# A wait for landed gathers on GpSimd, at every second subgroup of an edge attention

## What was changed

At every second subgroup (an even place in its group, the very first subgroup left out), and after the two waits that are there already, GpSimd waits on two more semaphores: until all four gathers of the subgroup before have landed, and until those of the one before that have. Each wait is followed by an increment of a semaphore that nobody waits for. The gathers themselves, their order and their buffers are unchanged.

```diff
@@ attention, block.gpsimd, step(s, g, j)
                 if sub(s):
                     (s + 1).count(pool, index_ready, held)
                     (s - (RG - 1)).count(pool, msg_done, held)
+                    if j % 2 == 0 and (s.k is not None or s.c):
+                        for back in (1, 2):
+                            old = s - back
+                            turn = (old.c // RG + 1) * 16 * GC
+                            pool.wait_ge(gathered[(j - back) % RG], turn if s.k is None else s.k * (PAIR // RG * 16 * GC) + turn)
+                            pool.sem_inc(held, 1)
                     for c in range(GC):
                         nc.gpsimd.indirect_dma_start(rows_kv[:, j, c, :], None, v.kv,
                                                      bass.IndirectOffsetOnAxis(index[:, j, c:c + 1], 0)).then_inc(gathered[j], 16)
```

## The computation

```python
Q = (x @ Wq + bq).reshape(n, H, DH)
K = (x @ Wk + bk).reshape(n, H, DH)
V = (x @ Wv + bv).reshape(n, H, DH)
score = jnp.sum(K[src] * Q[dst], axis=-1) / np.sqrt(DH)
score = jnp.exp(jnp.clip(score, -5.0, 5.0))
wV = jax.ops.segment_sum(V[src] * score[..., None], dst, num_segments=n)
z = jax.ops.segment_sum(score, dst, num_segments=n)
attn = (wV / (z[..., None] + 0.001)).reshape(n, D)
h = layer_norm(x + attn, gamma1, beta1)
h = h + jax.nn.relu(layer_norm(h, gamma2, beta2) @ Wo + bo)
```

## Where the time went without the edit

| what | before |
|---|---|
| median of 3 runs | 2470.93 us (2470.51 to 2473.3) |
| the profiled execution: time, span | 2469.3 us, 2467.2 us |
| busy, share of the span: TensorE, VectorE, ScalarE, GpSimd | 69%, 62%, 38%, 43% |
| first and last start of a gather in the attention | 1365.9 us, 2429.5 us |
| DMA busy share, 1350 to 2430 us | 0.44, at 134 GB/s |

### One profiled run, no edit

One profiled execution on the slowest core, in us unless ns is written; L12 is line 12 of the kernel. 1 busy time (PEld: TensorE's weight loads), 2 busy tenths in 40 slices (PEclk: granted clock), 3 DMA queues, 4 the chain that ended last, 5 costly groups with the idle time before them and its releaser, 6 DMA issues. The chain is left out here.

```text
span 2467.2 us, 48245 instructions
## 1 busy us (share of the span) xinstructions
PE 1690.5 (69%) x10046; PEld 1094.0 (44%) x10046; DVE 1533.0 (62%) x4662; ACT 943.9 (38%) x2812; POOL 1057.1 (43%) x1355
## 2 busy tenths in 40 slices
PE   1666666479988799999887355656555555655563
PEld 0111111146644465666554355555555554554553
DVE  8888888533355464333355467666666666666664
ACT  3888888433255443222111022222222222222223
POOL 3000000222244342100111677777777777777773
PEclk9999999999999899999999676676676767777666
DMA  1000000110111111011122544444444444444441
GB/s 71 0 0 0 0 0 0 35 38 25 31 38 43 47 56 44 28 33 30 37 81 86 171 120 136 135 135 134 134 135 135 135 133 135 134 134 135 131 123 51
DMA packets 149014, 189.14 MB, mean 77 GB/s; under 512 B 25812, under 2 KB 117333, under 8 KB 148949
## 3 DMA queue, kind: packets, MB, share of 16 engines
q0 software_dynamic: 38784, 105.96, 14.8%
q1 hardware_dynamic: 110164, 82.46, 10.7%
HBM read 163.28 MB, written 25.04 MB: 76 GB/s over the span
## 5 line engine op out<-in xcount | busy, mean ns | idle before, releaser
L1201 POOL DMA_INDIRECT counts<-keys_values,a_index x808 | 818.7, 1013 | 249.8 <-issue 245.5
L759 PE MATMUL z_bank<-y_parts,counts 128*128 128x384 bf16 x3750 | 676.6, 329 | 5.3 <-issue 5.3
L1279 PE MATMUL acc_bank<-counts 128*128 128x136 f32 x1616 | 355.0, 385 | 443.5 <-DVE counts L1395 394.0
L1279 PEld LDWEIGHTS acc_bank<-counts 128*128 128x128 f32 x1616 | 300.0, 269 | 488.4 <-DVE counts L1395 434.0
L759 PEld LDWEIGHTS z_bank<-y_parts,counts 128*128 (+1 forms) x3750 | 369.7, 99 | 239.4 <-issue 17.7
L476 PE MATMUL share_build<-right_build,left_build 128*128 128x300 bf16 x816 | 276.7, 443 | 128.9 <-DVE right_build L414 98.2
L1384 DVE TENSOR_TENSOR counts<-aq_bank,counts 128x512 f32<-128x512 f32 x202 | 139.7, 692 | 323.2 <-DMA counts<-keys_values,a_index 311.2
L1232 ACT ACTIVATE counts<-a_clipped 128x32 f32<-128x32 f32 x202 | 46.3, 229 | 766.4 <-DVE a_clipped L1400 766.4
L1266 PE MATMUL aq_bank<-counts 128*128 128x128 bf16 x2424 | 253.6, 281 | 19.0 <-DMA a_beta<-in_L_gnn_beta 16.7
L1266 PEld LDWEIGHTS aq_bank<-counts 128*128 128x128 bf16 x2424 | 229.7, 132 | 33.8 <-issue 19.0
L442 ACT ACTIVATE square_build<-iota_b_build,low_build 128x128 bf16<-128x128 bf16 x682 | 237.9, 386 | 2.2
(11 more groups left out here) (152 smaller groups left out, 1913.5 us busy)
## 6 DMA issues: line engine op xcount, KB each, us to landing
counts<-group_rel_rows SPq DMA_DIRECT2D x34, 768.0 KB, 4.9
counts<-keys_values,a_index POOLq DMA_INDIRECT x808, 2.8
self_term<-s_out SPq DMA_DIRECT2D x150, 64.0 KB, 1.6
s_in<-self_term SPq DMA_DIRECT2D x150, 64.0 KB, 1.8
residual<-x_in SPq DMA_DIRECT2D x75, 64.0 KB, 1.6
counts<-query_parts SPq DMA_DIRECT2D x34, 96.0 KB, 2.1
x_in<-in_x SPq DMA_DIRECT2D x50, 64.0 KB, 1.8
x_in<-residual SPq DMA_DIRECT2D x50, 64.0 KB, 1.8
```

The lines of the kernel that those rows point to most:

```text
L759: ins = nc.tensor.matmul(z_bank[k.slot()][:, 0:YW], lhs, y3[(p - 1) % 2][:, s, :], start=s == 0, stop=s == NT - 1)
L1201: nc.gpsimd.indirect_dma_start(rows_kv[:, j, c, :], None, v.kv, bass.IndirectOffsetOnAxis(index[:, j, c:c + 1], 0)).then_inc(gathered[j], 16)
L1279: ins = nc.tensor.matmul(acc_bank[ga.slot()][:, 0:TW], pick[:, s2.slot(3), c, :], msg[:, s2.slot(3), c, :], start=j == 2 and c == 0, stop= ...
```

## On the chip

The kernel now needs 11.1% more time.

The changed kernel takes 2745.58 us (median of 8 runs, 2740.8 to 2749.59) against 2470.72 us for the kernel before (8 runs, 2467.66 to 2473.3): a ratio of 1.1112, 95% interval 1.1099 to 1.1124. It is 275 us slower, 2.75 us for each of the 100 points of waiting.

The account below looks back on a forecast made before the run. GpSimd's issuing of gathers was taken to bound the attention at the end; 2470.9 us plus 175 us (1.75 us at 100 waits) less 10 us for fewer collisions gave 2636 us, range 2600 to 2675.

Parts of the forecast that it names:

- The landing: At each of the 100 added waits: a gather lands 2.6 to 2.8 us after its issue starts.
- The restart: After each added wait: GpSimd needs about its usual gap of 0.31 us from the semaphore to the next gather.
- The slow issues: In the attention's gathers: issues average 1.013 us against 0.946, 54 us in all; fewer collisions give back 10 us.
- The strongest way to the other side: At the gathers: empty queue lands at once, issues fall to 0.946 us, waits cost nothing: 2417 us; chance of faster 0.03.

## Afterwards

### Why the prediction was right in its direction and too small in its size

The forecast was 2636 us with a range up to 2675; 2745.6 us were measured. The main cause of the measured slowdown is the one that was forecast: GpSimd issues the gathers back to back and sets the end of the attention; the wait for the gather that it has just issued makes it stand still 100 times, and each time nothing is issued until that gather has landed (its rows are in the buffer) and GpSimd has started again. The profile after shows 275.5 us of idle time at exactly 100 waits, in place of 100 gaps of 0.30 us: 245 of the 275 us. Two runs hold this up. With only the wait for the older subgroup left, whose gathers have landed by then, the kernel took 2477.1 us, where the kernel before took 2474.8 us on the same chip. With both waits put one gather later, it took 2628.2 us (one run): an issue with its gap, 1.25 us, had fitted into the same 3.65 us.

- **The landing: right.** The prediction took 2.6 to 2.8 us from issue to landing out of the trace of before; the chain after shows 2.77 us. The Trainium skill, "DMA: Bandwidth & Descriptors", section "Anatomy of one DMA — SWDGE (gpsimd) path", gives a fixed cost of about 2.0 us for a DMA issued by GpSimd, mostly the confirmation that the data has arrived. The trace is near it: 2.8 us less an issue of 0.95 us leave 1.85 us, for 131 KB that were moved in it; how much of it is confirmation no run here shows.
- **The restart: the term that was mis-sized.** The prediction said that GpSimd, released by a semaphore, needs about its usual gap of 0.31 us, so that the next gather starts 3.0 us after the awaited one. It started 3.65 us after it in the median of the 100 points, and the standstills cost 245 us where 175 us had been forecast: 70 of the 110 us that were missing. The 0.31 us had been read beside a gather that waited for an index written by ScalarE, at 1380.50 us of the trace before; but that index was ready at 1380.17 us and GpSimd's previous issue ended at 1380.19 us (the two lines below), so it had not stood still. What a standing GpSimd needs is 0.75 to 0.77 us behind the last of the waits' instructions, at the points read in five kernels. With the wait hung on VectorE's product instead of the landing, the gather started 0.81 us after the product's end, so the delay is not one of the landing; with one of the two waits left out, the idle time fell by 0.06 us only, so it is not the waits' instructions either. What GpSimd does in the 0.75 us no run shows. Where the gathers follow one another no cost of it can be told: with the wait for the older subgroup alone the gap stayed 0.30 us at 93 of 100 points. That it passes there while an earlier gather is being issued fits the chain after, in which instructions of a later wait run at 1558.08 us, inside an issue that lasts from 1557.45 to 1558.40 us.

```profile
1379.24 0.95 POOL L1201 DMA_INDIRECT counts<-keys_values,a_index  x1 [0.30 <-issue]
...
1379.96 0.21 ACT L1216 ACTIVATE a_index<-a_src 128x4 int32<-128x4 int32 x1
```

The trace of before had a restart too, at the attention's first gather. The chain of waits there (start, duration, what):

```profile
1364.74 0.59 ACT a_index L1216 x5
1365.34 0.59 issue
1365.93 1.22 POOL counts L1201
```

The gather needs the first of five index writes (0.19 us each); it starts 0.59 us after the end of all five and 1.00 us after the end of the first. So the row does not give the restart, but bounds it between 0.59 and 1.00 us. This was the row for a GpSimd that stands still.

- **The slow issues: wrong sign.** The prediction took 10 us off, for collisions with other traffic that would become fewer. The issuing grew by 16.7 us (818.7 to 835.4 us). Most of the long issues (over 1.05 us; 158 of 193 before, 190 of 225 after) start inside one VectorE instruction, the comparison that builds the selection matrix, and the wait makes these collisions regular: the landing releases both engines, GpSimd's first issue starts 0.17 us (median) into that comparison, and 95 of the 100 first issues are long. With the comparison cut short, the first issue behind a wait took 0.94 us instead of 1.33 us and the kernel 2690.8 us, 55 us less. The same cut took 23 us off the kernel before, single runs both; so with it in both kernels the waits still cost about 240 us. The 32 us between the two cuts are not the collisions' share: in the kernel before, other collisions came in their place (the issues were still 33 us above 0.946 us each, in the changed kernel 11 us). Their share by the rows is the 16.7 us.
- **Not foreseen at all:** in the changed kernel the gap in front of the second gather behind a wait is 1.5 us instead of 0.30 us, 8 times, at every 96th gather, which is every second turn of GpSimd's loop: 10 us. Every run with standstills has them at the same eight gathers, up to 3.9 us long with both waits one gather later; the kernel before has no such gap. Their cause stays open. One of them:

```profile
1552.12 1.33 POOL L1207 DMA_INDIRECT counts<-keys_values,a_index  x1 [2.70 <-DMA counts<-keys_values,a_index]
...
1554.95 0.95 POOL L1207 DMA_INDIRECT counts<-keys_values,a_index  x1 [1.50 <-issue]
```

The sum by rows: 245 us of standstill, 16.7 us of slower issues, 10 us of those gaps make 272 us, which is the growth of the time from the first to the last gather (271.3 us). The strongest way to the other side, that an empty queue would land at once and let each issue run faster, failed at its first step: the landing stayed at 2.8 us; and the mean issue rose from 1.013 to 1.034 us.

### What to carry to other kernels

Here a wait cost the engine that sets the pace the time until the awaited event, less the work that it could still do meanwhile, plus the restart after the standstill; a wait for what had landed already cost nothing that could be measured. Ask first of a wait in another kernel whether the awaited event will be over when the engine comes to it. Take the restart from a row in which the engine had really stood still, never from one in which its previous instruction ended just as the semaphore came. And ask whom the same event releases: two engines that it sets going together can meet at the same place in every turn, as they did here at 95 of the 100 waits.

### What the runs showed of the hardware

How long a gather's issue becomes depends on where in VectorE's comparison it starts. In the traces of both kernels, counted by start after that of the comparison (rounded to 0.1 us), an issue that starts 0.1 us into it takes 1.35 to 1.43 us, at 0.2 us 1.24 to 1.35, at 0.3 us 1.14 to 1.25, at 0.4 us 1.05 to 1.15, and beyond 0.5 us the usual 0.95. So it ends about 1.5 us after the comparison's start, wherever it starts in that stretch; this is why an earlier release by 0.06 us brought nothing. One such collision in the kernel before:

```profile
1820.67 0.68 DVE L1387 TENSOR_TENSOR counts<-a_rel,iota_f 128x512 f32<-128x512 f32 x1
1820.87 1.30 POOL L1201 DMA_INDIRECT counts<-keys_values,a_index  x1 [0.30 <-issue]
```

There, 158 of the 164 gathers that start in the first 0.45 us of a comparison are long (the other six start within 0.05 us of its start or in the last 0.05 us of that stretch), and none of the 32 that start so in the reduction (one input) or of the 28 in the product of queries and keys (one input in PSUM, one in SBUF). With the comparison cut short in the kernel before, all 24 that start so in the product of values and exponentials (both inputs in SBUF) are long. An issue that is already under way when the comparison starts is not held up: of the 56 of the kernel before that start up to 0.9 us ahead of one, none is long. The Trainium skill, "SBUF — State Buffer", section "Who interferes with whom", says that a VectorE instruction with two inputs in SBUF contends with a GpSimd instruction that reads SBUF, and one with a single SBUF input, outside the modes that use both ports, does not. The counts agree with it: the comparison and the product of values and exponentials read two tensors in SBUF, and the gather takes its indices from there. Some 34 other long issues of the kernel before overlap the spreading of the queries, which reads one tensor in SBUF, in bfloat16; whether it runs in such a mode no run here shows.
